# A recurrent memory on one Trainium2 core: errors spread by TensorE from their column, and the norm's steps in another order

### What is the reference?

```python
def step(M, chunk):
    eta, alpha = means over the chunk's tokens of two sigmoids
    outputs = jnp.einsum('bci,boi->bco', chunk, M)
    ...
    k_mean = keys.mean(axis=1)
    v_target = value_gen(outputs).mean(axis=1)
    Mk = jnp.einsum('boi,bi->bo', M, k_mean)
    err = v_target - Mk
    update = err[:, :, None] * k_mean[:, None, :]
    M_new = alpha * M + eta * update
    M_new = gate * M_new + (1.0 - gate) * M
    M_norm = jnp.sqrt(jnp.sum(M_new * M_new, axis=(-2, -1), keepdims=True))
    scale = jnp.minimum(MAX_NORM / (M_norm + 1e-06), 1.0)
    return (M_new * scale, outputs)
```

### What does the change do?

Errors: `diag` and its DVE instruction go. PE takes the error column itself as the stationary operand, read 128 times over (`broadcast_to`), and the identity as the moving one: one product of 128 columns for each of the 8 sequences of a group instead of two of 512. It waits for `errs_done` instead of `diag_done`. The five unread products after the spreads go. ACT copies group 0's squared norms after one square of group 1 instead of three, and scales them by 1/900 in the copy, so that the root is norm/30. DVE makes `scale` with two instructions, an addition with a maximum of 1 and a reciprocal. The outputs of chunk c - 1 are no longer made at the end of that chunk, but in chunk c, each group's ahead of the wait for that group's norm; after chunk 7 both follow as before.

```diff
-                            pe.wait_ge(diag_done[g], c + 1)
+                            pe.wait_ge(errs_done[g], c + 1)
                             for k in range(2):
-                                mm = pe.matmul(ps_y[g][:, k, :], ones[:],
-                                               diag[:, g, k * HB:(k + 1) * HB, :].rearrange("p b d -> p (b d)"),
-                                               start=True, stop=True)
+                                for b in range(HB):
+                                    mm = pe.matmul(ps_y[g][:, k, b * D:(b + 1) * D],
+                                                   err_s[:, g, k * HB + b:k * HB + b + 1].broadcast_to([P, D]), ident[:],
+                                                   start=True, stop=True)
                                 mm.then_inc(spread_mm[g], 1)
                                 if g == 0 and k == 0:
                                     sums(1, c)
-                        keep_running(5)
...
-                    act.activation(norm2[:, g], ps_h[g][:, 0:GB], ACT.Copy).then_inc(norm_c[g], 1)
+                    act.activation(norm2[:, g], ps_h[g][:, 0:GB], ACT.Copy, scale=1.0 / MAX_NORM ** 2).then_inc(norm_c[g], 1)
...
-                                if g == 1 and b == 3:
+                                if g == 1 and b == 1:
                                     squared_norms(0, c)
...
+                            outputs(g, c - 1, c)
                             dve.wait_ge(norm_done[g], c)
-                            dve.tensor_scalar(norm_inv[:, g], norm[:, g], 1e-6, None, ALU.add).then_inc(ninv_a[g], 1)
-                            dve.wait_ge(ninv_a[g], c)
-                            dve.reciprocal(norm_inv[:, g], norm_inv[:, g]).then_inc(ninv_b[g], 1)
-                            dve.wait_ge(ninv_b[g], c)
-                            dve.tensor_scalar(scale[:, g], norm_inv[:, g], 30.0, 1.0, ALU.mult, ALU.min)\
-                               .then_inc(scale_done[g], 1)
+                            dve.tensor_scalar(norm_over[:, g], norm[:, g], 1e-6 / MAX_NORM, 1.0, ALU.add, ALU.max)\
+                               .then_inc(over_done[g], 1)
+                            dve.wait_ge(over_done[g], c)
+                            dve.reciprocal(scale[:, g], norm_over[:, g]).then_inc(scale_done[g], 1)
...
-                        dve.wait_ge(errs_done[g], c + 1)
-                        dve.tensor_tensor(diag[:, g], ident[:].rearrange("p (a d) -> p a d", a=1).broadcast_to([P, GB, D]),
-                                          err_s[:, g].rearrange("p (b a) -> p b a", a=1).broadcast_to([P, GB, D]),
-                                          ALU.mult).then_inc(diag_done[g], 1)
...
-                    outputs(0, c, c + 1)
-                    outputs(1, c, c + 1)
+                    if last:
+                        for g in range(G):
+                            outputs(g, c, c + 1)
```

More of the change, by code:

```diff
@@ L15 @@
 EPS = 1e-5
+MAX_NORM = 30.0
 N_HEAD = 16
@@ L397, in memory_program @@
             err_s = sb3("err_s", [P, G, GB])
-            diag = sb3("diag", [P, G, GB, D])
             mta = sb3("mta", [P, B, D])
@@ L403, in memory_program @@
             norm = sb3("norm", [P, G, GB])
-            norm_inv = sb3("norm_inv", [P, G, GB])
+            norm_over = sb3("norm_over", [P, G, GB])
             scale = sb3("scale", [P, G, GB])
@@ L414, in memory_program @@
                                   "v_mm", "v_done"))
[L415 to L418, removed]
+            err_done, errs_done, spread_mm, keep_done, mta_done, ssq_done = (
+                sems(n) for n in ("err_done", "errs_done", "spread_mm", "keep_done", "mta_done", "ssq_done"))
+            norm_mm, norm_c, norm_done, over_done, scale_done = (
+                sems(n) for n in ("norm_mm", "norm_c", "norm_done", "over_done", "scale_done"))
             block = c3.enter_context(nc.Block())
```

### What does the profiler show before the change?

One profiled execution on the slowest core, in us unless ns is written; L12 is line 12 of the kernel. 1 busy time (PEld: TensorE's weight loads), 2 busy tenths in 40 slices (PEclk: granted clock), 3 DMA queues, 4 the chain that ended last, 5 costly groups with the idle time before them and its releaser, 6 DMA issues.

```text
span 1161.8 us, 21383 instructions
## 1 busy us (share of the span) xinstructions
PE 1031.6 (89%) x6169; PEld 378.5 (33%) x6169; DVE 964.9 (83%) x2242; ACT 797.0 (69%) x1716; POOL 611.2 (53%) x1047
## 2 busy tenths in 40 slices
PE   4988887999998989999999899898998888999991
PEld 3744553222222322322222222232232222544440
DVE  8777773999999999999999999999999971568773
ACT  1454551178888888788888888888878787454550
POOL 6623323121646647457474574654745435677765
PEclk9999998999999999999999999999999999999996
DMA  5100004325234142351432523414235005377530
GB/s 164 14 1 0 0 0 95 84 43 111 57 67 106 43 103 80 71 111 50 81 98 53 111 74 68 104 41 106 76 75 111 21 21 171 110 229 196 170 120 14
DMA packets 101877, 94.39 MB, mean 81 GB/s; under 512 B 23102, under 2 KB 93183, under 8 KB 101769
## 3 DMA queue, kind: packets, MB, share of 16 engines
q1 hardware_dynamic: 94968, 80.19, 29.5%
q0 software_dynamic: 5504, 12.73, 3.1%
q10 hardware_dynamic: 1296, 0.20, 0.1%
HBM read 50.83 MB, written 42.92 MB: 81 GB/s over the span
## 4 chain that ended last, share of the span: by engine, by line
PE 38%; DVE 28%; issue 8%; POOL 8%; ACT 2%; POOLq 0%; ACTq 0%; DVEq 0%
DVE a_mx L1515 23%; PE ps_o L1046 14%; PE ps_x L1024 10%; POOL out L1662 6%; PE ps_s L1031 5%; PE ps_m L989 3%; PE ps_s L963 1%; PE ps_m L1005 1%; ACT a_prob L1130 1%; DVE a_attn L1417 1%; DVE a_stats L1453 1%; DVE x_tok L1448 1%; PE ps_m L1002 1%; PE ps_m L983 1%; ACT a_a_t L1144 1%
## 5 line engine op out<-in xcount | busy, mean ns | idle before, releaser
L1515 DVE TENSOR_REDUCE a_mx<-ps_x 128x1 f32<-128x512 f32 x1024 | 641.6, 684 | 54.8 <-PE ps_x L1024 50.5
L1130 ACT ACTIVATE a_prob<-ps_s 128x512 f32<-128x512 f32 x1024 | 542.8, 603 | 78.0 <-PE ps_s L1031 73.3
L1024 PE MATMUL ps_x<-ks,a_qs 48*128 48x512 bf16 x1024 | 328.3, 383 | 44.6 <-DVE a_mx L1515 43.3
L1031 PE MATMUL ps_s<-a_qs,ks 50*128 50x512 bf16 x1024 | 325.9, 384 | 8.7 <-ACT a_prob L1130 8.6
L1046 PE MATMUL ps_o<-a_prob,vaug 128*32 128x512 f32 x2048 | 273.6, 606 | 0.0
L1024 PEld LDWEIGHTS ps_x<-ks,a_qs 48*128 48x128 bf16 x1024 | 73.2, 93 | 347.0 <-DVE a_mx L1515 299.4
L1225 POOL CAST a_mx_parts<-a_mx 128x32 bf16<-128x32 f32 x32 | 6.6, 206 | 213.4 <-PE ps_m L987 167.8
L1662 POOL DMA_INDIRECT out<-vaug,e_ids x76 | 83.7, 1102 | 22.0 <-issue 22.0
L1031 PEld LDWEIGHTS ps_s<-a_qs,ks 50*128 50x128 bf16 x1024 | 72.7, 93 | 42.5 <-ACT a_prob L1130 38.4
L1252 POOL DMA_INDIRECT rows<-a_row,a_pos_i x64 | 64.8, 1013 | 28.4 <-issue 15.2
L1046 PEld LDWEIGHTS ps_o<-a_prob,vaug 128*32 128x32 f32 x2048 | 40.3, 108 | 74.4 <-issue 50.0
(11 more groups left out here) (264 smaller groups left out, 1557.0 us busy)
## 6 DMA issues: line engine op xcount, KB each, us to landing
stacks<-a_parts SPq DMA_DIRECT2D x192, 128.0 KB, 2.4
a_qs<-stacks SPq DMA_DIRECT2D x64, 192.0 KB, 4.4
ks<-stacks SPq DMA_DIRECT2D x64, 192.0 KB, 4.8
x_tok<-rows SPq DMA_DIRECT2D x19, 520.0 KB
rows<-vg_t SPq DMA_DIRECT2D x7, 520.0 KB, 4.8
a_qk<-in_L_ffn_W SPq DMA_DIRECT2D x13, 256.0 KB
a_z<-in_L_ffn_W SPq DMA_DIRECT2D x7, 256.0 KB
a_z_t<-in_L_ffn_W SPq DMA_DIRECT2D x6, 256.0 KB
```

The lines of the kernel that those rows point to most:

```text
L1024: pe.matmul(ps_x[:, bank(b, n), :], qs[b % 2][own, pair, qt * P:(qt + 1) * P], ks[b % 2][own, pair, :], start=True, stop=True).then_inc(mx ...
L1031: pe.matmul(ps_s[:, bank(i, n), :], ks[r][own, pair, kt * P:(kt + 1) * P], qs[r][own, pair, :], start=True, stop=True).then_inc(qk_mm, 1)
L1130: act.activation(prob[:, (s // 2) % RING, u % 4, :], ps_s[:, bank(i, u), :], ACT.Exp, scale=SCALE).then_inc(exp_done, EXP_STEP)
L1515: dve.tensor_reduce(mx[:, half, col:col + 1], ps_x[:, bank(b, n), :], AX.X, ALU.max)\
```

### What were the times without the change?

| | |
|---|---|
| three runs | 1165.92 us median (1162.47 to 1166.06) |
| the profiled execution | 1163.58 us, its span 1161.8 us |
| busy in the span | PE 89%, DVE 83%, ACT 69%, POOL 53% |
| 100 to 150 us (inside the chain of chunks) | PE 43.80, DVE 39.91, ACT 28.03, POOL 15.63 us of 50 |
| DMA in that stretch | share 0.00 |

### What happened to the run time?

New time over old: 0.9859, so faster.

The changed kernel takes 1148.91 us, median of 4 runs (1146.06 to 1152.22), against 1165.74 us, median of 4 runs of the kernel before (1162.47 to 1166.06): a ratio of 0.9859, 95% interval 0.9842 to 0.9875. The profiled execution took 1146.06 us, its span is 1144.3 us. The forecast was 1147.5, and 1146.4 for an execution like the one profiled before.

The account below looks back on a forecast made before the run. No engine is full; a chain of waits across engines, 15.87 us a chunk, bounds the stage. Gains of 6 x 2.54 + 1.96 = 17.2 us give 1146.4 from the profiled run, 1148.7 from the median; forecast 1147.5, range 1142 to 1153.

Parts of the forecast that it names:

- Errors: From group 0's hsum to the first new matrix: without diag, matrices start at 3.72 us instead of 5.86.
- Weights that change with each product: PE's spread of the error column: 0.113 us a record, so 16 records take 1.98 us, as the old spread.
- The rival with loads in series: PE's spreads: the 0.190 us load stands ahead of each record, 25 us more, 1189 us; chance 0.06.
- What is late next: PE: DVE waits 0.2 us for group 1's spread; squares allow the norm's product at 6.74, PE at 6.77.
- The unread products: Five products before the norm's product: removal alone worth nothing; with errors sooner, keeping them would cost 1.2 us.
- Copy, norm and outputs: ACT's copy at 7.13 instead of 9.47; one norm instruction less saves 0.20; unmoved outputs would end 0.4 late.
- Sum: Whole chain: a chunk of 13.33 us, 2.54 less; six chunks at 2.54 plus 1.96 give 17.2 us.
- The clock: PE in the chain: rival that without the unread products the clock falls to half, 21 us slower, 1184; chance 0.03.

Follow-up runs that it names:

- the later profile: The changed kernel run once more, nothing altered, beside the other runs on one chip: 1147.99 us (median of 4), ratio 0.9850 to the kernel before.
- the second profile: Repeat of the changed kernel without the two unread products left in each chunk: 1156.08 us (median of 4), ratio 0.9906 to the kernel before.

### Why was the prediction right?

- *Errors.* Right. The first matrix comes 2.04 us sooner, 2.14 were forecast; from err_s to the first matrix are 0.39 (77.12 to 77.51) where I took 0.25, and err_s itself comes 0.04 sooner. It is on the way, since the squares release the norm's product. That the product came 0.07 sooner than forecast all the same is luck: its load starts 2.50 after the first square (77.89 to 80.39), where I took 2.64 from the old trace, which has the product's start, and there the load came 0.15 earlier. The 0.10 and the 0.14 cancel.
- *Weights that change with each product.* Right: 0.113 us a record was taken, from the difference of two rows with different columns, so neither gives it alone; half a spread, 8 records, takes 0.89 us (75.62 to 76.51), 0.111 each. The rival with loads in series, and with it the rule of the Trainium skill, "TensorE: Matmul & The Clock Gate", Part 3, "What overlaps and what doesn't", that loads overlap only with other row groups, does not hold here: the 27.7 us of loads lie beside 28.8 us of products in 14 spreads of about 2 us.
- *What is late next.* Half right. DVE waits 0.2 us within its 4.44 for group 1's spread, as said. At the norm's product the working had squares and PE within 0.03 us, PE last (6.77 against 6.74). In the loop the squares are last, at 6.70, and PE alone, as the first round shows, would allow 6.58 and a copy 0.21 us sooner.
- *The unread products.* Right that they were worth nothing alone and something with the errors sooner; shown by taking them out before (15.86) and putting them back after (14.18). Their size was off: 1.2 forecast, 0.84 measured, since the load behind them is hidden and the product waits for the squares without them.
- *Copy, norm and outputs.* 0.28, 0.20 and 0.32 us a chunk by undoing each; for norm 0.20 and for outputs 0.4 were forecast, for the copy 0.23 (9.47 - 7.13 less 2.11 of the product). ACT idles 0.19 us ahead of its copy, not 0.4, and the 0.25 us that the outputs were to have to spare ahead of the norm step are used up.
- *Sum.* 17.40 against 17.2. The difference is the first of the seven, 13.13 us (60.56 to 73.69) against 15.88 (60.89 to 76.77), where I used the loop's numbers: it is the round in which the squares are done early. Undone one by one the parts do not add up to the whole (0.84 + 0.32 + 0.28 + 0.20 and the column's 1.48 are 3.12, the whole is 2.53). Copy and outputs are worth something only once the five products are gone, as the run with the column alone shows; without these two it is 1.48 + 0.84 + 0.20 = 2.52.
- *The clock.* I gave it 0.03, for the five that go; rightly for these. But I looked at idle time alone, and by that view I would also have called the two that stayed useless, as I did in the expectation for that run. They are worth some 7 us of the time, and 9.5 and 6.0 us of the chain in the two profiles without them.

The spread of the four runs, 1146.06 to 1152.22, most likely lies behind the chain. Only the fastest was profiled, but its chain agrees with that of the later profile within 0.01 us, and the mean granted clocks of the four follow their times: 0.985, 0.983, 0.982 and 0.977 from the fastest to the slowest. Behind the chain the granted clock falls for some microseconds at times that differ from run to run. Two stretches of 5 us at the same time, first of the changed kernel, then of the one with the five back, which is some 6 us earlier in its work:

```profile
195.00:200.00 5.00, 5.00 (x18) 1.56 (x17) 4.36 (x8) 1.67 (x3) 0.00 (x0) 1.00 0.00 0
```

```profile
195.00:200.00 5.00, 5.00 (x16) 1.56 (x16) 4.35 (x8) 0.00 (x0) 0.00 (x0) 0.50 0.04 7
```

That is why effects of 2 us are read here from the chain of each profile and not from the median.

### What carries over to other kernels?

In a chain of engines, follow one round by the timeline and recompute it instruction by instruction: 15 steps with durations from the old trace gave a round of 13.33 us where 13.34 came. Such an agreement can hide errors that cancel, so compare step by step and look at what released each step. An edit that is worth nothing alone, like taking out work that is hidden, can be worth much once another has uncovered it, so cost edits together and in order. And before a filler is taken out of TensorE's queue, look at the granted clock with and without it, also where PE hardly idles.

### What did the runs show of the hardware?

- A float32 stationary operand read 128 times from one column loads in 190 ns, like the contiguous one of the earlier trace rows, and hides beside the product before: 16 loads and products in 1.95 us.
- With products of 65 columns on both sides of a wait of 0.47 us the granted clock fell to its lower level of 1.2 of 2.4 GHz (0.54 over 7 us), and 16 records took 3.20 us instead of 1.98. It did not fall each time: in the second profile the same products and waits passed four times at 1.00 before. With two products of 504 columns among them it stayed at 1.00 in both profiled chains of the changed kernel, and with one in the single chain profiled.
- A product of 8 columns behind a full queue takes 0.28 us instead of 0.39: its weights load under the one before (load from 67.03, product from 67.14), where behind a wait both start together (80.39).
